# Reordering the first stage of a routed layer, and register loads without range checks

## What was changed

- `u_mm` counts halves of a sequence's product, and `scaled` waits for the half that holds its tile, where it waited for all four tiles.
- TensorE runs `through_time(1)` ahead of `through_mix(2)`, and `through_time(2)` ahead of `through_mix(3)`.
- ScalarE runs `turned(1)` ahead of `scaled(0)`, and the first sequence's `normed` parts, with `exps(0)` between them, ahead of `turned(3)`.
- VectorE and GpSimd take the statistics of the first sequence's sums ahead of those of the last sequence's input; VectorE interleaves `choose(0)` with `spread(2, 0)`, and runs `find_slots(0)` ahead of `gates(0)`.
- The grouped register reads leave out their runtime range checks. TensorE's own read of one value per block (`expert_of`) is as before.

```diff
--- before.py
+++ after.py
@@ -359,12 +359,14 @@
 
         def experts_of(engine, blocks):
             _, values = nc.values_load_multi_w_load_instructions(
-                block_expert[0:1, blocks.start:blocks.stop], engines=[engine], min_val=0, max_val=E - 1)
+                block_expert[0:1, blocks.start:blocks.stop], engines=[engine], min_val=0, max_val=E - 1,
+                skip_runtime_bounds_check_because="a block's row shifted by its region is one of the experts")
             return dict(zip(blocks, values))
 
         def rows_at(table, part):
             _, values = nc.values_load_multi_w_load_instructions(
-                table[0:1, part.start:part.stop], engines=[mybir.EngineType.SP], min_val=0, max_val=E * REGION - P)
+                table[0:1, part.start:part.stop], engines=[mybir.EngineType.SP], min_val=0, max_val=E * REGION - P,
+                skip_runtime_bounds_check_because="the rows are sums of counts inside the experts' regions")
             return zip(part, values)
 
         def wait_y(engine, i):
@@ -488,9 +490,10 @@
                 pool.tensor_tensor(out=rstd[n][:, first:end], in0=ve[n][:, first:end],
                                    in1=minus_half[:, 0:end - first], op=ALU.pow).then_inc(rstd_done[n], 1)
 
-            for s in range(SEQS):
+            for s in range(SEQS - 1):
                 one_over_std(0, CHUNKS * s, CHUNKS * (s + 1))
             one_over_std(1, 0, CHUNKS)
+            one_over_std(0, CHUNKS * (SEQS - 1), TILES)
             one_over_std(2, 0, CHUNKS)
             pool.wait_ge(rstd_done[2], 1)
             pool.tensor_tensor(out=shift3[:, 0:CHUNKS], in0=neg_mean[:], in1=rstd[2][:, 0:CHUNKS], op=ALU.mult) \
@@ -540,16 +543,16 @@
 
                 act.wait_ge(xt_mm, CHUNKS * (s + 1))
                 if s >= 2:
-                    act.wait_ge(u_mm, s - 1)
+                    act.wait_ge(u_mm, 2 * (s - 1))
                 act.activation(xt[s % 2][:], xt_ps[:, 0, :], ACT.Copy).then_inc(xt_out, 1)
 
             def scaled(s):
 
                 act.wait_ge(rstd_done[0], s + 1)
-                act.wait_ge(u_mm, s + 1)
                 if s >= 2:
                     act.wait_ge(ret_mm, CHUNKS * (s - 1))
                 for c, t in enumerate(tiles_of(s)):
+                    act.wait_ge(u_mm, 2 * s + c // 2 + 1)
                     act.activation(nmx[s % 2][:, c, 0:UW], u_of(c), ACT.Copy, scale=rstd[0][:, t:t + 1]) \
                         .then_inc(nm_done, 1)
                     if s:
@@ -581,15 +584,15 @@
             act.activation(mixt[:], mixt_ps, ACT.Copy, scale=scalars[:, 0:1]).then_inc(mix_out, 1)
             act.wait_ge(mix_mm, 2)
             act.activation(wide[:, E:WD], mix_ps, ACT.Copy, scale=scalars[:, 0:1]).then_inc(mix_out, 1)
+            turned(1)
             scaled(0)
-            turned(1)
             scaled(1)
             turned(2)
             scaled(2)
+            normed(0, 0)
+            exps(0)
+            normed(0, 1)
             turned(3)
-            exps(0)
-            normed(0, 0)
-            normed(0, 1)
             scaled(3)
             exps(1)
             normed(1, 0)
@@ -666,7 +669,8 @@
                     pe.wait_ge(xw_out, s)
                 for c in range(CHUNKS):
                     mm = pe.matmul(u_of(c), xt[s % 2][:, P * c:P * (c + 1)], wide[:], start=True, stop=True)
-                mm.then_inc(u_mm, 1)
+                    if c % 2:
+                        mm.then_inc(u_mm, 1)
 
             def through_time(s):
 
@@ -718,13 +722,13 @@
             through_time(0)
             through_mix(1)
             turn_tokens(2)
+            through_time(1)
             through_mix(2)
             turn_tokens(3)
-            through_time(1)
             pe.wait_ge(consts, 3)
             ranks(0)
+            through_time(2)
             through_mix(3)
-            through_time(2)
             ranks(1)
             through_time(3)
             pe.wait_ge(xt_out, SEQS)
@@ -1120,21 +1124,22 @@
             for c in range(CHUNKS):
                 dve.tensor_scalar(nmx[0][:, c, UW:], x[:, c, :], rstd[0][:, c:c + 1], None, ALU.mult) \
                     .then_inc(rx_first, 1)
-            for s in range(1, SEQS):
+            for s in range(1, SEQS - 1):
                 dve.wait_ge(x_loaded[s], 16)
                 run(spread(0, s))
 
             dve.wait_ge(consts, 6)
             run(spread(1, 0))
+            dve.wait_ge(x_loaded[SEQS - 1], 16)
+            run(spread(0, SEQS - 1))
             chosen_from = residual(0)
             dve.wait_ge(x1_done, CHUNKS)
-            run(spread(2, 0))
-            run(choose(0, chosen_from))
+            run(choose(0, chosen_from), spread(2, 0))
             less_top(0)
+            run(spread(1, 1))
             run(exponents(0))
-            run(spread(1, 1))
+            run(find_slots(0))
             run(gates(0))
-            run(find_slots(0))
 
             expert = {}
```

## The program it belongs to

```python
def attn(x, bind_key, unbind_key, gate, decay):
    bound = circ_conv(x, bind_key)                       # along the 128 features
    d = sigmoid(decay)
    decay_matrix = where(diff >= 0, d ** max(diff, 0), 0)  # diff = t - s
    hologram = einsum('ts,bsd->btd', decay_matrix, bound)
    return x + gate * circ_corr(hologram, unbind_key)

def ffn(x, router_w, w1, w2):                            # E, K = 8, 2; F = 512
    probs = softmax(xt @ router_w)
    top_p, top_i = top_k(probs, 2)
    for e in range(8):
        gate_e = sum(where(top_i == e, top_p, 0))
        out += gate_e[:, None] * (gelu(xt @ w1[e]) @ w2[e])

x = x + layernorm(attn(layernorm(x)))
x = x + layernorm(ffn(layernorm(x)))
```

## Where the time went without the edit

| | before |
|---|---|
| time, median of 3 runs | 143.54 us (143.17 to 144.42) |
| profiled execution: its own time / its span | 142.98 us / 141.2 us |
| PE (TensorE) busy | 115.2 us (82%) |
| DVE (VectorE) busy | 88.5 us (63%) |
| POOL (GpSimd) busy | 85.8 us (61%) |
| ACT (ScalarE) busy | 73.3 us (52%) |
| PE busy from 60 to 70 us and 90 to 120 us | 40.00 of 40 us |
| PE busy from 70 to 80 us / 80 to 90 us | 9.04 us / 9.28 us of 10 |
| PE busy from 40 to 50 us | 6.11 us of 10 |

### Its profile

The page is one execution under the profiler, slowest core; times in us unless marked ns, Lnnn a source line. Parts: engine busy times, 40 slices in busy tenths (PEclk is TensorE's granted clock), DMA queues, the critical chain, the costliest instruction groups (busy, mean ns, idle before and its releaser), DMA issues.

```text
span 141.2 us, 3649 instructions
## 1 busy us (share of the span) xinstructions
PE 115.2 (82%) x963; PEld 112.5 (80%) x963; DVE 88.5 (63%) x449; ACT 73.3 (52%) x192; POOL 85.8 (61%) x118
## 2 busy tenths in 40 slices
PE   6988579939957699999997997999999999992000
PEld 6978479839946599999997996999999999991000
DVE  1769496998999992609952617231631671899950
ACT  3035569801549985795546364555565556644000
POOL 6945731677778577277877878777764655530520
PEclk9999999986999779999999999999999999999855
DMA  2999980011113351164524516452118216147320
GB/s 26 272 373 407 381 239 0 0 57 61 40 61 93 95 132 62 39 141 112 167 68 108 133 56 155 113 137 73 60 56 278 79 37 186 42 111 200 97 76 0
DMA packets 19107, 17.04 MB, mean 121 GB/s; under 512 B 2368, under 2 KB 15936, under 8 KB 19088
## 3 DMA queue, kind: packets, MB, share of 16 engines
q1 hardware_dynamic: 14976, 11.33, 28.3%
q0 software_dynamic: 2240, 4.56, 9.8%
q10 hardware_dynamic: 1872, 0.92, 2.4%
HBM read 10.07 MB, written 6.73 MB: 119 GB/s over the span
## 4 chain that ended last, share of the span: by engine, by line
PE 48%; DVE 25%; DMA 4%; issue 4%; ACT 4%; DVEq 0%
PE ret_ps L772 20%; PE u_ps L760 11%; PE ret_ps L760 11%; DVE yk L1272 3%; DMA yk<-returned_dram 3%; DVE st L843 3%; PE ret_ps L683 2%; PE xt_ps L743 2%; DMA returned_dram<-y,xg 2%; DVE st L1197 1%; DVE mv L847 1%; PE u_ps L743 1%; DVE x L857 1%; PE u_ps L668 1%; ACT hid_t L613 1%
## 5 line engine op out<-in xcount | busy, mean ns | idle before, releaser
L524 POOL DMA_INDIRECT returned_dram<-y,xg x37 | 36.9, 996 | 18.0 <-issue 6.7
L772 PE MATMUL ret_ps<-w,hid_t 128*128 x312 | 41.4, 276 | 1.5 <-ACT hid_t L613 1.5
L504 POOL DMA_INDIRECT slots_dram<-rows,slot_of x32 | 31.6, 988 | 13.3 <-issue 8.2
L772 PEld LDWEIGHTS ret_ps<-w,hid_t 128*128 128x128 f32 x312 | 38.0, 192 | 1.9 <-issue 1.9
L760 PE MATMUL u_ps<-xg_t,w_now 128*128 128x128 f32 x160 | 22.2, 284 | 0.9 <-ACT xg_t L607 0.9
L1150 DVE COPY w_now<-w 128x512 f32 x30 | 12.3, 431 | 15.3 <-issue 12.4
L760 PEld LDWEIGHTS u_ps<-xg_t,w_now 128*128 128x128 f32 x160 | 20.3, 199 | 1.0 <-issue 1.0
L760 PE MATMUL ret_ps<-xg_t,w_now 128*128 128x128 f32 x152 | 20.8, 281 | 0.0
L760 PEld LDWEIGHTS ret_ps<-xg_t,w_now 128*128 128x128 f32 x152 | 19.1, 197 | 0.0
L613 ACT ACTIVATE hid_t<-u_ps 128x512 f32<-128x512 f32 x20 | 11.9, 596 | 10.9 <-PE u_ps L760 10.9
L613 ACT ACTIVATE hid_t<-ret_ps 128x512 f32<-128x512 f32 x19 | 11.3, 595 | 9.3 <-PE ret_ps L760 9.2
(11 more groups left out here) (177 smaller groups left out, 190.1 us busy)
## 6 DMA issues: line engine op xcount, KB each, us to landing
xg<-slots_dram SPq DMA_DIRECT2D x39, 65.0 KB, 2.2
w<-w_dram SPq DMA_DIRECT2D x1, 2048.0 KB, 10.4
yk<-returned_dram SPq DMA_DIRECT2D x3, 512.0 KB, 4.0
x<-x_dram SPq DMA_DIRECT2D x4, 256.0 KB, 5.7
out_dram<-x ACTq DMA_DIRECT2D x3, 256.0 KB, 3.8
returned_dram<-y,xg POOLq DMA_INDIRECT x37, 2.8
slots_dram<-pads SPq DMA_DIRECT2D x8, 65.0 KB
slots_dram<-rows,slot_of POOLq DMA_INDIRECT x32, 2.4
```

The costliest lines, as they stand in the source:

```text
L504: pool.indirect_dma_start(out=slots, out_offset=bass.IndirectOffsetOnAxis(ap=slot_of[:, t, k:k + 1], axis=0), in_=rows[:, t, k, :], in_off ...
L524: pool.indirect_dma_start(out=returned, out_offset=bass.IndirectOffsetOnAxis(ap=xg[i][:, ADDR:ADDR + 1].bitcast(I32), axis=0), in_=y[i][:] ...
L772: mm = pe.matmul(y_ps[i % 2][:, 0:D], hid_t[i % 2][:, c, :], w2[:, bass.ds(e, 1), c, :].rearrange("p a f -> p (a f)"), start=c == 0, stop= ...
```

## A guess before measuring

From about 51 us TensorE was taken to set the pace, so block start and its stalls counted: 143.54 - 1.7 (earlier blocks) - 1.4 (stalls removed) = 140.4 us, range 139.0 to 142.3.

## Timing with the edit

The kernel now needs 4.4% less time.

The kernel took 137.57 us (median of 6 runs, 137.12 to 138.65) against 143.45 us of before (median of 6, 143.17 to 144.42) on the same chip: a ratio of 0.9564 with a 95% interval of 0.9517 to 0.9611, 5.9 us less. The forecast was 140.4 us, so the gain was nearly twice as large as forecast.

A forecast was written before the change was run, and what follows sets the result against it.

The forecast's parts named there:

- Shorter reads should remove both: 1.4 us.: Among the blocks: TensorE's 0.81 us stall at 77.57 us and a similar one near 86 us both go, 1.4 us.
- So the blocks begin about 1.7 us earlier.: Start of the blocks: VectorE's and GpSimd's chains, brought forward by the reordering, let the blocks begin about 1.7 us earlier.
- The decay products: TensorE's decay products of the second sequence, first stage: start near 15.5 us instead of 20.15.
- The first sending: GpSimd's first row-sending DMA, behind the slots: near 25.2 us, 1.9 us earlier than 27.07.
- VectorE's sum: VectorE's durations added up in the first stage: second sequence's residual at about 24.4 us, 1.7 us earlier.
- the named way to a slower end: First blocks: five more rows at the lower clock cost 4.4 us, about 144.8 us; slower by over 1% had 0.04.
- The tail: Chain behind the last blocks: it moves with them, with no gain of its own.

## Review

### Why the prediction was right in direction and too small by half

The change reorders the first stage (TensorE takes the second sequence's decay products ahead of the third's mixing products, ScalarE starts on half of U, VectorE makes the first choice earlier) and drops the range checks of grouped register reads. The forecast was 140.4 us from 143.54 us, range 139.0 to 142.3. Measured were 137.57 us, 5.9 us less, below the range.

The main cause has two parts, and they add. With the range checks alone left out the kernel took 141.98 us beside 144.76 us of before, 2.8 us less; with the reordering alone it took 140.78 us, 4.0 us less. The ratios, 0.9821 and 0.9716, multiply to 0.9542; the whole change gave 0.9564 and 0.9535 in two comparisons. In the two traces that the forecast and the result were read from, the 2.7 us that the forecast missed are 1.3 us of the stalls, 0.7 us of the start of the blocks and 0.7 us behind it, on the first blocks.

1. On TensorE's two stalls behind VectorE's register reads: "Shorter reads should remove both: 1.4 us." The mechanism was right, the size was half: this is the term that failed by most. VectorE's stand of 3.95 us in front of its weight copy became 1.54 us, and both stalls of TensorE went. I sized a stall by the idle time in front of the late row (0.81 us, and about 0.6 us assumed for the second; its row shows 0.69). The pitch of the rows says more: two ordinary blocks take 3.79 us, the two stretches with a stall 5.26 and 5.03 us, so the stalls took 2.71 us. The idle time leaves out what follows a stall: rows that normally overlap (1.06 us long, 0.89 us apart) run one behind the other at the restart. With the range checks alone left out the kernel gained 2.8 us (1.7 to 3.4 by the interval), which fits the larger figure.

2. "So the blocks begin about 1.7 us earlier." They began 2.40 us earlier in the profiled pair (45.51 against 47.91 us). The decay products were placed well (15.5 us forecast, 15.38 measured). The first sending (25.2 and 25.02) was hit by luck: the forecast had it behind the slots, as before, but the slots were there at 23.21 us, and the sending waited for ScalarE's rows, which came at 24.10 us. The step that was short is VectorE's sum: the second residual started at 23.95 us, not at 24.4, and from there to its row that releases ScalarE's second exponentials VectorE took 8.25 us, not 8.48 as before. The move of TensorE's order is needed: with it undone the first row of products started at 48.23 us, about 1 us of it for the lower clock in that trace, and the kernel took 140.32 us. It isn't enough: with it as the only move, and the checks left out, the residual started at 25.56 us and the kernel took 139.81 us, against 137.58 us of the whole change on the same chip.

3. The clock was a risk in the forecast, not a gain. "[M]ore of the first blocks run at the lower clock" was the named way to a slower end, and it went the other way in the profiled pair: before ran its first blocks at 1.2 GHz, after at 2.4 GHz, which is most of 0.74 us that the first blocks gained. That is an accident of this pair. A second trace of the kernel after has its first row at the lower clock (2.05 us) from the same start, and that execution took 137.77 us against 137.12 us: 0.65 us is what the lower clock cost there. Six more idle products in the kernel before, which keep TensorE busy nearly up to the first blocks, put these at the full clock and gave 0.7 us (144.03 beside 144.76 us), just clear of the noise.

4. What the forecast did not see at all is that the old order risks the lower clock on the path itself. TensorE stood idle for 2.63 us from 16 us on in before. In the trace that the forecast was read from, the clock did not fall behind that gap. In three other kernels with that order it did: with the range checks alone left out the second decay products then took 4.77 us and not 3.41, and the second residual started 1.52 us later than in before. The new order has no such gap there, and in none of four traces of kernels with it does the clock fall there. With TensorE's move as the only one of the reordering, the residual came 2.05 us earlier than without it, of which these 1.52 us are the clock. That would explain how before can take 143.05 to 145.10 us while after stays at 137.1 to 138.7 us, and why the gain was 7.1 us beside one chip's before and 5.9 beside another's. That the longer executions of before itself are those with the lower clock there is inferred: no trace of one was taken. Their granted clock, averaged over the execution, points the same way: of 13 executions on one chip the two at 0.945 and 0.946 took 143.05 and 143.34 us, the eleven at 0.924 to 0.936 took 144.37 to 145.10 us. But on another chip one at 0.936 took 143.22 us; the average does not say where the clock fell. The Trainium skill, "TensorE: Matmul & The Clock Gate", section "What's actually happening", says that the gate follows how busy the array has recently been, on the chip's own time and not counted from the start of the kernel. The traces fit this: the same gap of 2.6 us left the clock at 1.00 in one trace and was followed by 0.50 in another.

The tail behaved as forecast: it moved with the last blocks, to 0.1 us.

### What to carry to other kernels

Size a stall in a pipelined engine by the pitch of its rows over a whole period, ordinary against disturbed, and not by the idle time in front of the late row; here the latter gave 1.5 us where 2.7 were lost. In a stage where engines feed each other in turn, look for the product that a finished engine could already do while it waits for another's copy: moved up it started the chain earlier here (by 0.5 us alone), and it also closed a gap of TensorE behind which the lower clock had cost 1.5 us in other traces. One trace shows one place where the clock fell: before a change is priced, look for gaps of TensorE in front of work on the path, whether or not the clock fell behind them this time.

### What the runs showed of the hardware

- Grouped register reads from on-chip memory cost VectorE 3.81 to 3.95 us for eight values with range checks and 1.46 to 1.69 us without (second and third group, eight traces), so 0.48 to 0.49 and 0.18 to 0.21 us a value. ScalarE's nine took 3.4 to 3.5 us with and 1.3 to 1.4 us without. The Trainium skill, "Runtime: NRT & Kernel Launch", section "Instruction fetch mechanics", gives about 0.2 us a register for loads that it describes as coming from HBM; the unchecked reads here, from on-chip memory, come to nearly the same.
- The granted clock takes the two levels 1.00 and 0.50, and TensorE was fully busy in the stretches at 0.50 that are shown. They begin behind an idle gap or in its last part: in before the clock averaged 0.83 over the microsecond from 47 us on, and the first row started at 47.91 us. Where such a stretch lands differs between executions of the same kernel: on the first blocks in one trace of the kernel after, on idle products in the other.
- A wait that names one engine can have been another's: one of the stalls behind the reads was put down to ScalarE's GELU in before, and to VectorE's scaling, the true one by the kernel's own waits, with the reordering alone.
